# Quarter-step lags for every operation of a pair, with new places for the MLP stages

**Profile.** How to read it: one execution, slowest core, us unless ns; L and a number is a source line. 1 busy time by engine, 2 the same in 40 slices (tenths; PEclk the granted TensorE clock), 3 DMA queues, 4 the chain that set the end, 5 groups by cost and what they waited for, 6 DMA issues and landing times.

```text
span 231.4 us, 3954 instructions; the slowest of 8 cores (225.7 to 231.4 us)
## 1 busy us (share of the span) xinstructions
PE 206.0 (89%) x1396; PEld 178.7 (77%) x1396; DVE 166.4 (72%) x319; ACT 173.7 (75%) x353; POOL 114.1 (49%) x97
## 2 busy tenths in 40 slices
PE   7668998999899299799999999999996889779994
PEld 6557997899897168587888999999885576557993
DVE  1424898989866998499866966679648998999003
ACT  2365665699999977989926699957979999986610
POOL 2007448888800672594076768646800002754961
PEclk9997999999999859999999999999999999999999
DMA  3999985622891773989993722029004752810001
GB/s 86 212 275 218 200 321 216 190 93 91 171 267 64 218 213 78 318 262 313 267 298 131 261 105 91 0 99 346 35 0 136 223 191 77 263 49 3 0 0 45
DMA packets 13683, 37.17 MB, mean 161 GB/s; under 512 B 1312, under 2 KB 3424, under 8 KB 12896
## 3 DMA queue, kind: packets, MB, share of 16 engines
q1 hardware_dynamic: 13664, 36.93, 53.2%
HBM read 36.59 MB, written 0.33 MB: 160 GB/s over the span
## 4 chain that ended last, share of the span: by engine, by line
PE 45%; ACT 17%; DVE 14%; DMA 10%; issue 6%; SPq 4%; POOL 3%; DVEq 0%; POOLq 0%
PE pf L580 14%; DMA w2raw<-w 10%; PE po L551 7%; PE ph L108 6%; PE pz L108 6%; PE pxy L108 5%; PE pxy L538 4%; ACT dec L724 3%; DVE dec L876 3%; ACT dec L726 2%; ACT L743 2%; DVE xt L860 2%; DVE u L929 1%; ACT h L743 1%; DVE pxy L897 1%
## 5 line engine op out<-in xcount | busy, mean ns | idle before, releaser
L395 POOL TENSOR_TENSOR wlo<-wraw,whi 128x512 fp32r<-128x512 f32 x32 | 42.2, 1342 | 26.2 <-DVE whi L851 26.2
L580 PE MATMUL pf<-w2raw,h 128*128 128x256 f32 x192 | 44.7, 382 | 3.0 <-DMA w2raw<-w 2.5
L580 PEld LDWEIGHTS pf<-w2raw,h 128*128 128x128 f32 x192 | 35.3, 190 | 8.1 <-DMA w2raw<-w 3.0
L860 DVE SCALAR_TENSOR_TENSOR xt<-pxy,par,xt 128x255 f32<-128x255 f32 (+2 forms) x96 | 38.7, 471 | 0.0
L410 POOL TENSOR_TENSOR sqacc<-sqacc,sq 128x512 f32<-128x512 f32 x16 | 21.4, 1335 | 30.8 <-ACT sq L735 30.3
L401 POOL TENSOR_TENSOR w1lo<-w1raw,w1hi 128x1024 fp32r<-128x1024 f32 x10 | 24.6, 2456 | 20.7 <-DVE w1hi L857 20.7
L724 ACT ACTIVATE dec<-srow,tokpar 128x256 f32<-128x256 f32 x64 | 31.8, 496 | 3.6 <-DVE dec L890 3.5
L551 PE MATMUL po<-oraw,yg 128*128 128x256 f32 x128 | 32.0, 393 | 1.8 <-DVE yg L906 1.6
L876 DVE TENSOR_TENSOR dec<-dec,pz 128x768 f32<-128x768 f32 x32 | 29.6, 947 | 5.3 <-ACT dec L726 5.3
L538 PE MATMUL pxy<-dec,xtok 128*64 128x256 f32 (+1 forms) x256 | 26.5, 346 | 3.7 <-DVE dec L876 3.7
L551 PEld LDWEIGHTS po<-oraw,yg 128*128 128x128 f32 x128 | 23.8, 195 | 6.7 <-DVE yg L906 3.1
(11 more groups left out here) (122 smaller groups left out, 472.9 us busy)
## 6 DMA issues: line engine op xcount, KB each, us to landing
wraw<-w_xz SPq DMA_DIRECT2D x16, 512.0 KB, 6.2
srow<-cs_rows SPq DMA_DIRECT2D x16, 512.0 KB, 5.7
w2raw<-w SPq DMA_DIRECT2D x6, 1024.0 KB, 9.9
w1raw<-w SPq DMA_DIRECT2D x10, 512.0 KB, 7.8
oraw<-w_out SPq DMA_DIRECT2D x16, 257.0 KB, 4.9
lrow<-ln_rows SPq DMA_DIRECT2D x5, 384.0 KB, 7.5
w1raw<-w SPq DMA_DIRECT2D x4, 256.0 KB, 7.6
dec<-w_bcdt SPq DMA_DIRECT2D x1, 384.0 KB, 10.9
```

Of the source, the lines that this page charges most:

```text
L395: pool.tensor_tensor(wlo[:, q % 2, part], wraw[:, q % 3, part], whi[:, q % 2, part].bitcast(F32), ALU.subtract).then_inc(w_split, 1)
L580: last = pe.matmul(pf[:, t * DM:(t + 1) * DM], h[:, j, t * P:(t + 1) * P], w2raw[:, l % 2, j, :], start=(j == t == 0), stop=(j == KH - 1), ...
L860: return dve.scalar_tensor_tensor(dst[:, k:TOK], src[:, 0:TOK - k], par[:, p0 + TAPS - 1 - k:p0 + TAPS - k], dst[:, k:TOK], ALU.mult, ALU.add)
```

**Timings so far.**

- median of 3 runs: 234.53 us (232.88 to 235.17)
- the profiled execution: time, span of its slowest core: 233.19 us, 231.4 us
- spans of the 8 cores: 225.7 to 231.4 us
- granted TensorE clock of the 8 cores, as a share of 2.4 GHz: 0.970 to 0.992
- PE busy (TensorE): 206.0 us, 89%
- ACT busy (ScalarE): 173.7 us, 75%
- DVE busy (VectorE): 166.4 us, 72%
- POOL busy (GpSimd): 114.1 us, 49%
- DMA: 37.17 MB, 161 GB/s over the span

**Task.**

```python
z, x, BC, dt = split(xn @ W_in)              # 4096, 4096, 256, 64 columns
x, BC = silu(causal_conv4(x)), silu(causal_conv4(BC))
L = exp(where(tril, cs_i - cs_j, -inf))      # per head, cs = cumsum(dt * A)
y = einsum(C, B, L, dt * x) + D * x
yg = y * silu(z)
mixer = (yg * rsqrt(mean(yg * yg) + eps) * norm_w) @ W_out
for i in range(6):                           # beside the mixer, from the same xn
    f = gelu(f @ W1[i].T + b1[i]) @ W2[i].T + b2[i] + f
    if i < 5:
        f = layernorm(f) * g[i] + b[i]
out = hidden + mixer + f
```

**Change tried.** Each operation of a pair gets a lag of its own in `PAIR_AT`, counted in quarter steps from four times the pair's step in its A or B block, and the engines walk quarter steps (`places`) instead of steps. `MLP_AT` has new numbers nearly throughout. Against the order before, in quarter steps: outputs and finish go from 8 to 9, tokens and output_rows stay at 13, product_g goes from 0 to 2, decays1 from 2 to 1, copy_tokens from 11 to 10, times_g0 from 2 to 4 and times_g1 from 3 to 4, mask_first from 1 to 2 and mask_rows from -3 to -2, load_o from 2 to 3. The loads and splits of weights and the loads of rows were issued along with the pair two before, also across the turn from one block of a kind to the next; they are now counted from their own pair: load_w from -11 to -10, w_hi from -4 to -3, w_lo0 and w_lo1 from -7 and -6 to -8 and -7, load_srow from -8 to -4. For pairs 8 and 9, the first of the second group, the splits so fall late in the first B block (places 56 to 65) instead of around the end of the first A block (25 to 32). The walks of ScalarE and GpSimd are rewritten in the same way as those shown.

```diff
+PAIR_AT = {
+    "outputs": ("B", 9),
+    "output_rows": ("B", 13),
+    "tokens": ("A", 13),
+    "project_x": ("A", 2),
+    "project_z": ("A", 3),
+    "product_g": ("B", 2),
+    "conv0": ("A", 0),
+    "silu_z": ("A", 1),
+    "silu_x": ("A", 5),
+    "decays0": ("B", 1),
+    "decays1": ("B", 1),
+    "square": ("B", 18),
+    "scale_o": ("B", 7),
+    "copy_tokens": ("A", 10),
+    "finish": ("B", 9),
+    "w_hi": ("A", -3),
+    "taps": ("A", 5),
+    "mask_first": ("B", 2),
+    "mask_rows": ("B", -2),
+    "times_g0": ("B", 4),
+    "times_g1": ("B", 4),
+    "add_squares": ("B", 18),
+    "w_lo0": ("A", -8),
+    "w_lo1": ("A", -7),
+    "load_srow": ("B", -4),
+    "load_w": ("A", -10),
+    "load_o": ("B", 3),
+}
+
+
 MLP_AT = {
-    "load_first0": [None, 7, 14, 47, 60, 95],
-    "load_first1": [None, 13, 28, 49, 64, 118],
-    "load_second": [None, 7, 47, 57, 75, 84],
-    "load_rows": [None, 45, 54, 86, 118, None],
-    "inverse_deviation": [5, 24, 59, 85, 121, None],
-    "bias_rows": [18, 43, 63, 90, 126, None],
-    "residual": [23, 52, 63, 112, 146, None],
-    "w1_lo0": [None, 9, 24, 46, 72, 118],
-    "w1_lo1": [None, 13, 31, 58, 113, 129],
-    "transposes": [12, 43, 69, 90, 129, None],
-    "first0": [None, 16, 49, 75, 95, 135],
-    "first1": [None, 17, 49, 75, 95, 137],
-    "first2": [None, 23, 52, 77, 96, 140],
-    "first3": [None, 32, 55, 80, 99, 143],
-    "second0": [-2, 35, 53, 78, 103, 140],
-    "second1": [3, 36, 60, 83, 106, 144],
-    "second2": [6, 36, 61, 84, 115, 144],
-    "second3": [6, 39, 61, 84, 115, 145],
-    "x_hi": [9, 46, 68, 86, 129, None],
-    "hidden0": [None, 14, 50, 72, 93, 136],
-    "hidden1": [None, 18, 50, 73, 93, 143],
-    "hidden2": [None, 30, 55, 74, 111, 146],
-    "hidden3": [None, 31, 57, 81, 112, 146],
-    "sums": [7, 36, 61, 86, 114, None],
-    "normalised": [12, 40, 65, 87, 125, None],
-    "x_full": [12, 43, 69, 89, 127, None],
-    "x_lo": [13, 44, 72, 92, 130, None],
-    "w1_hi0": [None, 8, 21, 48, 76, 118],
-    "w1_hi1": [None, 14, 47, 57, 82, 129],
+    "load_first0": [None, 0, 7, 45, 63, 80],
+    "load_first1": [None, 3, 30, 50, 78, 118],
+    "load_second": [None, 5, 39, 77, 81, 83],
+    "load_rows": [None, 31, 60, 80, 128, None],
+    "inverse_deviation": [2, 28, 59, 79, 113, None],
+    "bias_rows": [17, 41, 55, 86, 124, None],
+    "residual": [23, 49, 73, 86, 136, None],
+    "w1_lo0": [None, 4, 31, 43, 73, 112],
+    "w1_lo1": [None, 16, 39, 54, 110, 132],
+    "transposes": [12, 45, 70, 88, 122, None],
+    "first0": [None, 15, 47, 75, 95, 134],
+    "first1": [None, 19, 47, 77, 95, 137],
+    "first2": [None, 26, 56, 78, 101, 141],
+    "first3": [None, 28, 57, 81, 113, 146],
+    "second0": [4, 34, 53, 81, 102, 143],
+    "second1": [4, 36, 60, 83, 107, 146],
+    "second2": [6, 41, 63, 84, 115, 146],
+    "second3": [6, 41, 65, 85, 117, 147],
+    "x_hi": [10, 43, 69, 87, 130, None],
+    "hidden0": [None, 11, 46, 73, 93, 132],
+    "hidden1": [None, 19, 49, 74, 93, 137],
+    "hidden2": [None, 26, 54, 74, 111, 140],
+    "hidden3": [None, 28, 56, 76, 111, 143],
+    "sums": [6, 38, 69, 87, 115, None],
+    "normalised": [10, 40, 69, 88, 118, None],
+    "x_full": [10, 42, 70, 89, 130, None],
+    "x_lo": [10, 43, 72, 93, 133, None],
+    "w1_hi0": [None, 7, 36, 48, 78, 99],
+    "w1_hi1": [None, 10, 45, 54, 78, 137],
 }
...
+def due(stage, at):
+
+    kind, lag = PAIR_AT[stage]
+    return pair(kind, (at - lag) // 4) if (at - lag) % 4 == 0 else None
+
+
...
     tiled = lambda ap: ap.rearrange("(t p) d -> p t d", p=P)
-    steps = range(LEAD, len(ORDER) + LAG)
+    places = range(4 * LEAD, 4 * (len(ORDER) + LAG))
...
 
-            for n in steps:
-                mlp(4 * n)
-                if (q := pair("B", n)) is not None and q + 2 < NQ:
-                    load_srow(q + 2)
-                mlp(4 * n + 1)
-                if (q := pair("A", n + 1)) is not None and 3 <= q + 2 < NQ:
-                    load_w(q + 2)
-                mlp(4 * n + 2)
-                if (q := pair("B", n)) is not None:
+            for at in places:
+                mlp(at)
+                if (q := due("load_srow", at)) is not None and q > 1:
+                    load_srow(q)
+                if (q := due("load_w", at)) is not None and q > 2:
+                    load_w(q)
+                if (q := due("load_o", at)) is not None:
                     load_o(q)
-                mlp(4 * n + 3)
-                if n == 3:
+                if at == 12:
                     store_rows()
-                if n == 7:
+                if at == 28:
                     first_rows()
...
 
-            for n in steps:
-                mlp(4 * n)
-                if (q := pair("B", n)) is not None and q % GROUP == 0:
+            for at in places:
+                mlp(at)
+                if (q := due("product_g", at)) is not None and q % GROUP == 0:
                     product_g(q)
-                if (q := pair("B", n - 2)) is not None:
+                if (q := due("outputs", at)) is not None:
                     outputs(q)
-                mlp(4 * n + 1)
-                if (q := pair("B", n - 3)) is not None:
+                if (q := due("output_rows", at)) is not None:
                     output_rows(q)
-                if (q := pair("A", n - 3)) is not None:
+                if (q := due("tokens", at)) is not None:
                     tokens(q)
-                mlp(4 * n + 2)
-                if (q := pair("A", n)) is not None:
+                if (q := due("project_x", at)) is not None:
                     project_x(q)
-                mlp(4 * n + 3)
-                if (q := pair("A", n)) is not None:
+                if (q := due("project_z", at)) is not None:
                     project_z(q)
-                if n == 1:
+                if at == 7:
                     steps_by_token()
...
 
-            for n in steps:
-                mlp(4 * n)
-                if (q := pair("B", n - 2)) is not None:
+            for at in places:
+                mlp(at)
+                if (q := due("finish", at)) is not None:
                     add_dx(q)
                     gate(q)
-                if (q := pair("A", n - 1)) is not None and q + 2 < NQ:
-                    w_hi(q + 2)
-                mlp(4 * n + 1)
-                if (q := pair("A", n - 1)) is not None:
+                if (q := due("w_hi", at)) is not None and q > 1:
+                    w_hi(q)
+                if (q := due("taps", at)) is not None:
                     taps(q)
-                if (q := pair("B", n)) is not None and q % GROUP == 0:
+                if (q := due("mask_first", at)) is not None and q % GROUP == 0:
                     mask_rows(q)
-                if (q := pair("B", n + 1)) is not None and q % GROUP:
+                if (q := due("mask_rows", at)) is not None and q % GROUP:
                     mask_rows(q)
-                mlp(4 * n + 2)
-                if (q := pair("B", n)) is not None:
+                if (q := due("times_g0", at)) is not None:
                     times_g(q, 0)
-                mlp(4 * n + 3)
-                if (q := pair("B", n)) is not None:
+                if (q := due("times_g1", at)) is not None:
                     times_g(q, 1)
```

More of the change, by code:

```diff
@@ L467, in mlp @@
                     w1_lo(l, 1)
-            for n in steps:
-                mlp(4 * n)
-                if n == 3:
+            for at in places:
+                mlp(at)
+                if at == 12:
                     step_rows()
-                if (q := pair("B", n - 5)) is not None:
+                if (q := due("add_squares", at)) is not None:
                     add_squares(q)
-                mlp(4 * n + 1)
-                if (q := pair("A", n)) is not None and q + 2 < NQ:
-                    w_lo(q + 2, 0)
-                mlp(4 * n + 2)
-                if (q := pair("A", n)) is not None and q + 2 < NQ:
-                    w_lo(q + 2, 1)
-                mlp(4 * n + 3)
+                if (q := due("w_lo0", at)) is not None and q > 1:
+                    w_lo(q, 0)
+                if (q := due("w_lo1", at)) is not None and q > 1:
+                    w_lo(q, 1)
             pool.wait_ge(meansq_done, 1)
@@ L816, in mlp @@
                     hidden_tiles(l, 3)
-            for n in steps:
-                mlp(4 * n)
-                if n == 1:
+            for at in places:
+                mlp(at)
+                if at == 4:
                     silu_bc()
-                if (q := pair("A", n)) is not None:
+                if (q := due("conv0", at)) is not None:
                     conv0(q)
-                mlp(4 * n + 1)
-                if (q := pair("A", n)) is not None:
+                if (q := due("silu_z", at)) is not None:
                     silu_z(q)
-                if (q := pair("A", n - 1)) is not None:
+                if (q := due("silu_x", at)) is not None:
                     silu_x(q)
```

(14 more changed lines are left out.)

**Estimate beforehand.** TensorE was taken to bound most of the kernel, busy 206.0 of 231.4 us. Four shorter waits gave 6.3 us; two thirds, 4.2, off the 234.53 median left 230.3, stated as 230.5 us, range 225.5 to 235.5.

**After the run.** New time over old: 0.9643, so faster.

The changed kernel takes 225.72 us (median; 224.68 to 225.85) against 233.61 us before; the ratio is 0.9643, with a 95% interval of 0.9586 to 0.9700. The profiled execution took 225.53 us, with a span of 223.8 us on its slowest core, core 1. The engines do the same work; what goes is idle time and, on TensorE, some busy time: the same 1396 matmuls took 204.1 us instead of 206.0.

The account below looks back on a forecast made before the run.

Parts of the forecast that it names:

- the sum: TensorE waits at layer 0's w2, the next w2 load, the normalised rows and the decay multiplications: together 6.3 us saved.
- Some comes back: Part of the 6.3 us is lost again, as VectorE paces the second B block as much as TensorE; tail nearly unchanged.
- Two thirds, 4.2, leave 230.3: Of the 6.3 us saved on TensorE's waits, 4.2 are kept, taken off the median of 234.53 us.
- The four waits: TensorE's waits for layer 0's w2, the next w2, normalised rows and decay multiplications can shrink, by 6.3 us together.
- The discount: Only two thirds of the 6.3 us kept, because VectorE also paces the second B block and the tail keeps its order.
- The first and second: Layer 0's opening w2 matmuls behind pair 0's projections save 1.6 us; next w2 load at 39, not 47, saves 0.9.
- The third: At the turn to the first B block, VectorE normalises before pair 1's two multiplications, saving 1.9 of 3.9 us.
- The fourth: Outputs get one place more behind the decay multiplications; half of that 3.7 us wait, 1.9, is saved.
- The rival: Cumulative-sum rows placed closer to their pair: 0.5 us wait in 16 pairs adds 8 us, to 238.5; slower chance 0.17.

**Why the prediction was right in direction and wrong in size.**

Forecast were 230.5 us and a gain of 4.0; measured were 225.72 and, against 233.61, a gain of 7.9.

**The cause of the gain.** Lags and places fit each other, and only together. With the new lags of nine operations and all else old the kernel took 1.026 of the time before (interval 1.015 to 1.037); with those lags old and all else new (the MLP places, the order of loads and weight splits) it took 246.59 us in its one run; both together took 0.964. On the kernel before, no moved place gained anything clear: the normalised rows of the second MLP layer earlier 0.9955 (0.9896 to 1.0015), with the loads and uses of w2 moved as well 0.9956, with the w1 split too 1.0058, ScalarE's last Gelu visit of the first A block earlier 1.0100. In the three runs with the rows earlier, the freed wait was followed by another, of 1.5 to 1.6 us on nearly every core. By medians of the cores, the changed kernel reaches the first exponential 3.0 us sooner, goes from there to the second group's product of C and B in 93.7 instead of 95.0 us, and passes the second B block in 39.7 instead of 41.9. The second B block took 39.6 to 40.4 us on every core of the profiled executions that had the new lags and (nearly all) the new places, and 41.8 to 43.6 where either were old.

The product that opens this block was itself moved by two places; counted from the last z projection, which kept its place, the way to the last output fell as much, from 44.1 to 41.9 us. Of the 2.2 us, 1.2 lie at the start: the first exponential follows the product's first matmul by 2.8 instead of 4.0 us, as TensorE now transposes tokens ahead of the product and ScalarE no longer waits 1.52 us for them. The new lags alone give that too (2.6). The other 1.0, from the first exponential to the last output (38.2 to 37.2), takes both: it was 39.5 with the lags alone and 38.1 with those lags old.

**The step that failed: the sum counted the waits of TensorE alone, and a third of it was then taken off ("Some comes back", "Two thirds, 4.2, leave 230.3").** The four waits came out about right together: on the lines that the forecast named, the slowest cores show 12.7 us before and 5.8 after, 6.9 less where 6.3 were forecast. What had no term is TensorE's busy time: the same matmuls took 1.9 us less on the slowest cores (206.0 to 204.1) and 2.9 less by the median of the 8 cores (205.7 to 202.8), with a mean granted clock of 0.995 instead of 0.982. Behind the wait at the turn the clock was at its lower level on all 8 cores before and on four after. The discount was too large on the slowest cores: TensorE's idle time as a whole (span less busy time) fell by 5.7 us, so 1.2 of the 6.9 came back and not 2.1. The span of 231.4 us so fell by 7.6, where 4.2 were forecast: 0.6 more by the waits, 0.9 by the discount, 1.9 by the busy time. By the medians of the 8 cores, though, idle time fell by 3.2 us (22.4 to 19.2) for some 6.4 less in those waits; there half came back, and the busy time made up for it. The place of the discount was wrong in either count: the second B block, which was to give some back, took 2.2 us less, and TensorE's waits in it fell from 6.4 to 4.0; the tail stayed at 21.0 by the median. Undiscounted, the sum of 6.3 would have given 228.2 us.

Nor did the forecast look at ScalarE, which sets the first exponential: its idle time up to there fell from 21.8 to 19.1 us by the medians, with the same work. This is the same gain seen on another engine and does not add to the sum on TensorE.

**The terms.** The first and second, 1.6 us for layer 0's w2 at the start and 0.9 for the next wait on w2, were swapped on the core that was read: the longest there, 1.58, was that of layer 2, ended at 98.27 us, and the opening one 0.94; on the other seven cores the opening wait was 1.6 to 2.1. TensorE's waits for w2, 2.5 in all, did go. Moving both on the kernel before brought nothing beyond the rows. The third, 1.9 for the normalised rows ahead of pair 1's multiplications, came close under the new layout alone, where the wait at the turn was 1.78 us instead of 3.90: with that one number put back it was 3.50, and the ratio rose from 0.9643 to 0.9741, some 2.3 us of 233.61, though the intervals overlap (0.9622 to 0.9861 for this run); the way from the first exponential to the second product grew by 1.1 us. On the kernel before the same move shortened the wait from 3.9 to 2.18 us and that way by 0.2. The fourth, 1.9 for the decay multiplications, showed 1.4 (3.7 to 2.3), though the new lags alone made that wait longer, 5.1.

**The rival.** The feared loss from row loads placed closer to their use was small: on the slowest core VectorE waited 1.4 us for one in the second B block, which took 40.4 us there and 39.7 by the median. The first rows were issued at 47.08 us instead of 57.74, as the weights of pairs 8 and 9 no longer stood in front of them (SyncE took from 45.52 to 57.09 us to issue the three weight loads ahead of the rows); that the load order could help was not in the forecast, and no run shows that it did.

**Two pages of the Trainium skill beside this.** "ScalarE: Activation LUTs", What ACT_TABLE_LOAD costs, puts a table load at about 1283 ns; the trace agrees, with 1.28 us each. The changed kernel has 26 of them and the one before 28; moving ScalarE's last Gelu visit of the first A block alone left 28, and the time did not fall. "Perfetto Trace Analysis", Optimization Strategy, says to find the gaps on the engine in question and what blocks it there, and then "how to make those dependencies start sooner, or complete faster". The gaps were found so; that closing two or three of them need not pay is what the moves on the kernel before showed, at 0.9956 and 1.0058.

What stays open: which moves of the first A block bring the first exponential forward was not isolated by a run (with the Gelu visit put back in the changed kernel it came as early, 67.8 against 67.3 us); neither the new places nor the new order of loads was tried with all else as before; and no run sets the granted clock apart from the waits that it goes with.

**What to carry to other kernels.**

A wait on the busiest engine is worth its length only if nothing stands right behind it; so look for the next wait before counting the first. In this layout, with several waits of like size, a single moved operation was worth nothing. Do not take the busy time of that engine as fixed either: read the granted clock behind each long wait, on every core. Undoing a part of a good layout can cost more than doing that part alone gains: late rows and a late load cost about 3 per cent (0.9643 to 0.9959), and early ones gave 0.4 on the old layout, within its noise; parts of a joint change are not priced one by one. Read the waits of the engines that feed the busiest one, too, and cut the run by moments that every version has, on all cores.

**What the runs showed that was not expected.**

The second B block took 41.9 us on all 8 cores before, to the first decimal, while the time to the first exponential ran from 67.9 to 72.0; so most of the spread between cores is made before the first B block. After its wait at the turn, 3.90 us on every core before, TensorE fell to the lower level of its clock on all of them, and its 16 output matmuls took 2.41 to 2.83 us instead of 1.52. In the changed kernel that wait is 1.78 us on every core, and all 8 run the same program; on four of them the matmuls then took 2.44 to 2.83 us, on the other four 1.64 to 1.65. With the rows and w2 early on the old order they took 1.65 on one core, after 2.17 us idle. So how long TensorE was idle did not by itself decide whether the clock fell. The granted clock from 74 to 84 us was 0.78 before and 0.83 after on the slowest cores, a mean over its two levels, 1.2 and 2.4 GHz.
